# One order of pieces for all engines, or one order for each engine

### What does this kernel compute?

```python
x = x + attention(layernorm(x), ...)    # (16, 512, 128), 16 heads of 8
x = x + experts(layernorm(x), ...)      # 8 experts of 176, top 2, and a shared one of 352

# attention: k, q, v = short_conv(x @ W.T + b, taps of 4); k, q to unit length; v = silu(v)
# b = sigmoid(x @ Wbeta.T + bbeta) * k, and v is scaled in the same way; then chunk by chunk:
T = jnp.tril(Bi @ KiT, k=-1)
inv = jnp.linalg.inv(eyeC + T)
Ui = inv @ (Vi - Bi @ W_t)
W_new = W_t + KiT @ Ui
W_avg_new = coef1 * W_avg + coef2 * W_t + KiT @ (Ui * w_i)
O_i = Qi @ W_avg * a + Qi @ W_t * c + T_mat * (Qi @ KiT) @ Ui
```

### What does the change do?

The table becomes five, one for each engine, with numbers that count that engine's own list. A piece that an engine has no instructions for may be left out of its table. `PLACES["pe"]` has no `split`: there the piece held no instruction, only two waits of TensorE, for the first weights and for the scaled ones. The excerpt shows the numbers of some kinds; the others are renumbered likewise.

```diff
@@ -161,61 +161,118 @@
 PLACES = dict(
-    ln1=(0, 18, 37, 38),
-    xn1=(1, 26, 148, 276),
-    split=(2, 10, 15, 215, 216, 306),
...
-    prep=(3, 4, 6, 13, 16, 24, 36, 39, 52, 53, 54, 55, 60, 63, 64, 75, 76, 93, 94, 131, 141, 147, 161, 163, 165,
-    166, 186, 190, 198, 203, 213, 227, 242, 259, 265, 271, 277, 294, 311, 323, 348, 355, 362, 377, 398, 419, 429,
-    442, 469, 487, 491, 521),
-    warm=(5, 11, 12, 14, 19, 20, 21, 22, 23, 27, 28, 29, 30, 32, 35, 40, 41, 42, 46, 47, 49, 50, 56, 59, 61, 62, 65,
-    66, 69, 70, 77, 90, 97, 98, 99, 101, 108, 114, 115, 116, 119, 120, 134, 135, 136, 138, 195, 201, 209, 231, 249,
-    272),
-    carry=(7, 31, 113, 299),
-    conv=(9, 17, 80, 84, 204, 206, 382, 386),
...
-    convv=(34, 137, 287, 435),
-    inverse=(25, 110, 230, 412),
...
-    u=(139, 143, 146, 160, 170, 194, 200, 229, 236, 258, 264, 282, 290, 310, 331, 345, 414, 420, 425, 431, 439, 455,
-    461, 478, 535, 540, 544, 549, 561, 570, 579, 584),
-    w=(140, 144, 149, 162, 189, 199, 217, 233, 255, 261, 269, 286, 297, 320, 338, 395, 418, 423, 428, 434, 445, 457,
-    471, 499, 537, 542, 547, 554, 567, 575, 581),
-    S=(142, 232, 288, 344, 433, 480, 548, 591),
...
-    O=(219, 238, 319, 378, 456, 502, 580, 602),
...
-    oT=(260, 399, 527, 608),
-    xout=(263, 413, 532, 611),
...
-    ffn=(273, 281, 283, 284, 289, 293, 295, 302, 307, 308, 314, 321, 322, 326, 327, 330, 332, 333, 339, 342, 343,
-    347, 350, 351, 352, 358, 359, 360, 363, 365, 366, 368, 369, 396, 397, 407, 408, 417, 421, 424, 427, 432, 437,
-    438, 441, 443, 446, 447, 448, 449, 450, 451, 452, 458, 459, 460, 464, 465, 466, 467, 474, 475, 481, 482, 483,
-    484, 489, 490, 494, 495, 496, 497, 509, 518, 528, 529, 536, 538, 539, 543, 545, 551, 552, 553, 557, 559, 560,
-    565, 566, 568, 569, 571, 572, 573, 574, 576, 577, 578, 582, 583, 585, 586, 587, 588, 589, 592, 593, 594, 599,
-    600, 601, 605, 606, 607, 609, 615, 616, 617, 618, 619, 620, 621, 622, 623, 624, 625, 626, 627, 628, 629, 630,
-    631, 632, 633, 635, 636, 637, 638, 639, 640, 641, 642, 643, 644, 645, 646, 649, 650, 651, 652, 654, 655, 656,
-    657, 658, 659),
...
+    pe=dict(
+        prep=(0, 1, 2, 6, 7, 11, 21, 22, 25, 27, 30, 33, 34, 36, 37, 39, 43, 44, 47, 52, 60, 65, 69, 72, 76, 77,
+        81, 83, 87, 89, 93, 97, 110, 116, 121, 124, 127, 139, 144, 149, 158, 161, 166, 181, 187, 192, 199, 211,
+        241, 245, 250, 255),
+        warm=(3, 4, 5, 8, 9, 10, 12, 13, 14, 15, 16, 17, 18, 19, 20, 23, 24, 26, 28, 29, 31, 32, 35, 38, 40, 41,
+        42, 45, 46, 48, 49, 50, 51, 53, 54, 55, 56, 57, 58, 62, 84, 86, 90, 91, 94, 95, 96, 99, 100, 113, 114, 125),
+        S=(59, 101, 132, 160, 209, 242, 279, 313),
+        u=(61, 64, 67, 70, 73, 78, 82, 98, 109, 115, 119, 129, 133, 145, 157, 163, 193, 198, 202, 208, 212, 224,
+        232, 238, 263, 268, 272, 278, 283, 292, 301, 308),
...
+        Z=(74, 92, 108, 122, 137, 152, 176, 196, 213, 226, 251, 269, 282, 302, 318),
+        rep=(80, 103, 104, 105, 106, 107, 281, 319),
+        O=(88, 111, 150, 183, 225, 256, 303, 322),
+        oT=(118, 188, 260, 327),
+        xout=(120, 190, 262, 329),
+        ffn=(126, 128, 130, 134, 135, 136, 140, 141, 142, 143, 146, 147, 148, 153, 154, 155, 156, 162, 164, 165,
+        167, 168, 169, 170, 171, 172, 173, 174, 175, 177, 178, 179, 180, 184, 185, 186, 189, 191, 194, 197, 201,
+        203, 204, 206, 207, 214, 215, 217, 218, 219, 220, 221, 222, 223, 228, 229, 230, 231, 233, 234, 236, 237,
+        239, 240, 243, 244, 246, 247, 248, 249, 253, 254, 257, 258, 259, 261, 264, 266, 267, 271, 273, 274, 276,
+        277, 284, 285, 286, 288, 289, 290, 291, 293, 294, 295, 296, 298, 299, 300, 305, 306, 307, 309, 310, 311,
+        312, 314, 315, 316, 317, 320, 321, 323, 324, 325, 326, 328, 330, 331, 332, 333, 334, 335, 336, 337, 338,
+        339, 340, 341, 342, 343, 344, 345, 346, 347, 348, 349, 350, 351, 352, 353, 354, 355, 356, 357, 358, 359,
+        360, 361, 362, 363, 364, 365, 366, 367, 368, 369),
+    ),
...
+    act=dict(
+        ln1=(0, 13, 17, 20),
+        split=(1, 8, 14, 21, 26, 66),
+        prep=(2, 3, 4, 6, 9, 10, 11, 12, 18, 19, 22, 23, 24, 25, 27, 28, 29, 31, 33, 34, 35, 41, 45, 46, 48, 50,
+        51, 54, 55, 56, 60, 61, 62, 63, 74, 76, 78, 88, 94, 99, 106, 107, 113, 126, 135, 136, 137, 165, 179, 186,
+        189, 196),
+        conv=(5, 7, 30, 32, 57, 59, 130, 131),
+        inverse=(15, 36, 65, 139),
...
+    dve=dict(
+        ln1=(0, 18, 29, 30),
+        xn1=(1, 20, 94, 162),
+        carry=(2, 21, 88, 150),
+        split=(3, 4, 5, 6, 7, 8),
+        prep=(9, 10, 11, 12, 13, 14, 22, 23, 24, 25, 26, 27, 28, 35, 36, 37, 38, 39, 40, 67, 72, 73, 74, 75, 76,
+        77, 100, 101, 102, 103, 104, 105, 138, 143, 144, 145, 146, 147, 148, 179, 180, 181, 182, 183, 184, 250,
+        260, 261, 262, 263, 264, 265),
+        conv=(15, 16, 45, 50, 111, 113, 227, 231),
+        convv=(17, 69, 161, 266),
...
+        xout=(149, 247, 345, 405),
+        ln2=(151, 249, 346, 406),
+        xn2=(152, 251, 347, 407),
+        ffn=(154, 155, 156, 157, 163, 164, 166, 167, 170, 171, 173, 174, 176, 177, 187, 188, 189, 190, 196, 197,
...
+    pool=dict(
+        split=(0, 36, 37, 79, 80, 106),
+        bias=(38, 102, 103, 104),
+        mix=(39, 59, 81, 109),
+        values=(40, 71, 101, 126),
+        cross=(41, 42, 43, 44, 45, 46, 47, 48, 49, 50, 51, 52, 53, 54, 55, 60, 61, 62, 63, 64, 65, 66, 67, 68, 69,
+        70, 72, 73, 74, 75, 82, 83, 84, 85, 87, 88, 89, 90, 91, 92, 96, 97, 98, 99, 100, 111, 112, 113, 114, 115,
+        116, 117, 119, 120, 121, 122, 124, 125, 127, 128),
+        stage=(56, 78, 86, 105, 110, 169, 170, 214),
...
+    sp=dict(
+        rep=(0, 1, 4, 6, 8, 11, 12, 13),
+        spread=(2, 3, 5, 7, 9, 14, 15, 16),
+        store=(10, 17, 18, 19),
+    ),
 )
...
-def order():
+def order(who):
 
     items = []
-    for kind, places in PLACES.items():
+    for kind, places in PLACES[who].items():
         if kind in ("split", "warm"):
             instances = [(0, (kind, part)) for part in range(len(places))]
...
-ORDER = order()
-
-
-def steps(body):
-
-    for c, item in ORDER:
+ORDERS = {who: order(who) for who in PLACES}
+
+
+def steps(body, who):
+
+    for c, item in ORDERS[who]:
         body(Step(0, c), c, item)
 
 
...
-            steps(body)
+            steps(body, "pe")
...
```

More of the change, by code:

```diff
@@ L163 @@
 PLACES = dict(
-    ln1=(0, 18, 37, 38),
-    xn1=(1, 26, 148, 276),
-    split=(2, 10, 15, 215, 216, 306),
-    mix=(33, 150, 240, 313),
-    prep=(3, 4, 6, 13, 16, 24, 36, 39, 52, 53, 54, 55, 60, 63, 64, 75, 76, 93, 94, 131, 141, 147, 161, 163, 165,
-    166, 186, 190, 198, 203, 213, 227, 242, 259, 265, 271, 277, 294, 311, 323, 348, 355, 362, 377, 398, 419, 429,
-    442, 469, 487, 491, 521),
-    warm=(5, 11, 12, 14, 19, 20, 21, 22, 23, 27, 28, 29, 30, 32, 35, 40, 41, 42, 46, 47, 49, 50, 56, 59, 61, 62, 65,
@@ L180 @@
-    convv=(34, 137, 287, 435),
-    inverse=(25, 110, 230, 412),
-    solve=(43, 44, 45, 48, 57, 58, 71, 72, 73, 74, 81, 82, 88, 89, 91, 92, 95, 96, 103, 107, 109, 111, 118, 123,
[5 rows of a table removed]
[L188 to L191, removed]
-    u=(139, 143, 146, 160, 170, 194, 200, 229, 236, 258, 264, 282, 290, 310, 331, 345, 414, 420, 425, 431, 439, 455,
-    461, 478, 535, 540, 544, 549, 561, 570, 579, 584),
@@ L194 @@
-    w=(140, 144, 149, 162, 189, 199, 217, 233, 255, 261, 269, 286, 297, 320, 338, 395, 418, 423, 428, 434, 445, 457,
-    471, 499, 537, 542, 547, 554, 567, 575, 581),
-    S=(142, 232, 288, 344, 433, 480, 548, 591),
-    Z=(184, 210, 235, 257, 291, 316, 356, 426, 440, 479, 488, 546, 556, 562, 595),
-    rep=(179, 234, 246, 353, 430, 541, 555, 596),
-    spread=(196, 237, 334, 415, 463, 550, 564, 597),
-    O=(219, 238, 319, 378, 456, 502, 580, 602),
-    osquare=(239, 379, 503, 603),
-    osum=(244, 384, 504, 604),
@@ L203 @@
-    onorm=(256, 389, 511, 610),
-    oT=(260, 399, 527, 608),
-    xout=(263, 413, 532, 611),
-    ln2=(266, 416, 533, 612),
-    xn2=(267, 422, 534, 614),
-    store=(517, 634, 647, 648),
-    ffn=(273, 281, 283, 284, 289, 293, 295, 302, 307, 308, 314, 321, 322, 326, 327, 330, 332, 333, 339, 342, 343,
[7 rows of a table removed]
-    route=(340, 485, 590, 653),
-    bias=(8, 285, 477, 613),
+    pe=dict(
[7 more added lines that the diff above has]
+        232, 238, 263, 268, 272, 278, 283, 292, 301, 308),
+        w=(63, 66, 68, 71, 75, 79, 85, 102, 112, 117, 123, 131, 138, 151, 159, 182, 195, 200, 205, 210, 216, 227,
+        235, 252, 265, 270, 275, 280, 287, 297, 304),
+        Z=(74, 92, 108, 122, 137, 152, 176, 196, 213, 226, 251, 269, 282, 302, 318),
[4 more added lines that the diff above has]
+        ffn=(126, 128, 130, 134, 135, 136, 140, 141, 142, 143, 146, 147, 148, 153, 154, 155, 156, 162, 164, 165,
[7 rows of a table added]
+    ),
@@ new lines @@
+    act=dict(
[6 more added lines that the diff above has]
+        inverse=(15, 36, 65, 139),
+        silu=(16, 39, 85, 153),
```

(41 more changed lines are left out.)

### What did one profiled run look like?

How to read it: one execution, slowest core, us unless ns; L and a number is a source line. 1 busy time by engine, 2 the same in 40 slices (tenths; PEclk the granted TensorE clock), 3 DMA queues, 4 the chain that set the end, 5 groups by cost and what they waited for, 6 DMA issues and landing times.

```text
span 244.7 us, 6605 instructions; the slowest of 8 cores (241.8 to 244.7 us)
## 1 busy us (share of the span) xinstructions
PE 206.2 (84%) x2468; PEld 162.0 (66%) x2468; DVE 165.6 (68%) x461; ACT 141.2 (58%) x362; POOL 89.6 (37%) x150
## 2 busy tenths in 40 slices
PE   0298766798778896999999998999899999979891
PEld 0266524575345552788987686789678899859891
DVE  4346749897699967698998677899546471316533
ACT  2277244565456855985696573558676437375342
POOL 5133690008600397771000899610039401450000
PEclk9999998899999999999999999999999999999997
DMA  5994000000000000110200011020000000000000
GB/s 102 294 321 192 0 3 0 0 0 4 0 4 0 3 3 0 25 36 3 54 3 0 3 36 25 27 51 0 3 4 3 25 0 4 0 24 0 1 3 21
DMA packets 6720, 7.81 MB, mean 32 GB/s; under 512 B 2592, under 2 KB 5792, under 8 KB 6432
## 3 DMA queue, kind: packets, MB, share of 16 engines
q1 hardware_dynamic: 6688, 7.38, 11.0%
HBM read 6.07 MB, written 1.31 MB: 30 GB/s over the span
## 4 chain that ended last, share of the span: by engine, by line
PE 52%; DVE 18%; ACT 10%; issue 8%; DMA 5%; POOL 5%; SPq 2%; ACTq 0%; DVEq 0%; POOLq 0%
PE ps_f L554 6%; DVE tmp L1145 5%; PE ps_f L768 4%; DVE X L1147 4%; PE ps_f L555 4%; PE ps_f L556 4%; PE ps_f L758 4%; PE ps_f L754 3%; POOL G L1368 3%; PE ps_prep L597 3%; PE ps_a L627 3%; DMA c_all<-in_consts 3%; PE ps_b L610 2%; DVE cv L1094 2%; PE ps_w L636 2%
## 5 line engine op out<-in xcount | busy, mean ns | idle before, releaser
L554 PE MATMUL ps_f<-x2T_high,w_low 128*128 128x256 f32 (+1 forms) x106 | 34.8, 328 | 1.4 <-issue 1.4
L1145 DVE TENSOR_TENSOR tmp<-G,X 128x480 f32<-128x480 f32 (+14 forms) x60 | 29.4, 490 | 5.9 <-POOL G L1368 3.8
L555 PE MATMUL ps_f<-x2T_low,w_high 128*128 128x256 f32 (+1 forms) x106 | 29.8, 281 | 0.0
L556 PE MATMUL ps_f<-x2T_high,w_high 128*128 128x256 f32 (+1 forms) x106 | 29.7, 280 | 0.0
L1268 DVE TENSOR_TENSOR hid<-silu,ps_f 128x256 f32<-128x256 f32 x51 | 21.1, 418 | 11.5 <-ACT silu L966 8.9
L966 ACT ACTIVATE silu<-ps_f 128x256 f32<-128x256 f32 x51 | 19.4, 383 | 16.4 <-PE ps_f L556 15.6
L768 PE MATMUL ps_f<-c_all 128*128 128x256 f32 x104 | 28.5, 413 | 0.0
L1147 DVE TENSOR_TENSOR X<-X,tmp 128x480 f32<-128x480 f32 (+14 forms) x60 | 26.0, 433 | 1.4
L1368 POOL TENSOR_TENSOR G<-X,K 128x240 f32<-128x240 f32 (+14 forms) x60 | 24.8, 449 | 0.6
L1403 POOL TENSOR_TENSOR UF<-Uh 128x128 f32<-128x128 f32 x8 | 4.5, 561 | 52.3 <-ACT Uh L910 52.3
L554 PEld LDWEIGHTS ps_f<-x2T_high,w_low 128*128 128x128 f32 (+1 forms) x106 | 19.5, 184 | 5.7 <-issue 4.0
(11 more groups left out here) (194 smaller groups left out, 472.7 us busy)
## 6 DMA issues: line engine op xcount, KB each, us to landing
whole<-in_split SPq DMA_DIRECT2D x1, 1925.0 KB, 12.6
w_all<-in_weights SPq DMA_DIRECT2D x1, 1216.0 KB, 16.2
UX<-u_rows SPq DMA_DIRECT2D x16, 64.0 KB, 2.3
c_all<-in_consts SPq DMA_DIRECT2D x1, 516.0 KB, 13.6
u_rows<-KTb SPq DMA_DIRECT2D x2, 256.0 KB, 15.5
out_y<-x SPq DMA_DIRECT2D x4, 128.0 KB, 1.9
xin<-in_x SPq DMA_DIRECT2D x1, 384.0 KB, 14.5
c_all<-in_consts SPq DMA_DIRECT2D x1, 339.0 KB, 6.9
```

Source lines behind the costliest of these rows:

```text
L554: pe.matmul(o, lhs[1], rhs[0], start=True, stop=False)
L555: pe.matmul(o, lhs[0], rhs[1], start=False, stop=False)
L556: return pe.matmul(o, lhs[0], rhs[0], start=False, stop=True)
L1145: solve_chain.step(dve.tensor_tensor(tmp[:, :, :, 0:m], over(Ts, 1, 2), over(Xu[:, :, :, s], 3, m), ALU.mult))
```

### How fast was the old version?

| what | value |
|---|---|
| time, median of 3 runs | 246.48 us (246.17 to 247.55) |
| span of the profiled execution | 244.7 us, slowest of 8 cores (241.8 to 244.7) |
| TensorE (PE) matmul busy | 206.2 us, 84% of the span |
| VectorE (DVE) busy | 165.6 us, 68% |
| ScalarE (ACT) busy | 141.2 us, 58% |
| GpSimd (POOL) busy | 89.6 us, 37% |
| share of the chain that ended last | PE 52%, DVE 18%, ACT 10%, issue 8%, DMA 5%, POOL 5% |

### What was predicted before the run?

The prediction took TensorE as the limit from 100 us on and dependent small steps before, so only idle time could be won: 246.5 + 1.2 - 1.8 - 0.5 = 245.4 us, range 241.8 to 248.6.

### Did it help?

The kernel now needs 2.0% more time.

The change made the kernel slower: 251.55 us median (251.24 to 252.28, 4 runs) against 246.85 us (246.17 to 247.55, 4 runs), a ratio of 1.0203 with a 95% interval of 1.0172 to 1.0233. The loss is 4.7 us. Of the executions of a program on eight cores some fall into a slower state, in which the cores of one die take some per cent longer at a lower clock: ratios and intervals here use the others alone, medians use all.

A forecast was written before the change was run, and what follows sets the result against it.

The forecast's parts named there:

- From 100 us on TensorE is saturated: TensorE busy for all 20.00 us of 100 to 120 us, 15.93 and 15.79 in the two 20 us stretches before.
- hardly: Late part: hardly moves, as 111 expert pieces stand ahead of the last "O" on TensorE before and after.
- First preparation: Start of kernel: third warm piece delays v by 1.0 us, later root on ScalarE 0.3 us; together +1.2 us.
- Second preparation: From the norms to the first link: 10 warm pieces, not 14; eight matmuls fewer at 0.223 us, -1.8 us.
- Recurrence of the second stage: Second stage: last link after 18 expert pieces, not 21, scores before its first link; shorter waits, an estimated -0.5 us.
- The strongest way to a slower end: Six warm pieces (2.7 us) behind the first link, solve sets that link: 249.0 us; slower by over 0.5%: 0.27.

### Why was the prediction wrong?

**The main cause.** The loss is made in the first 91 us, ahead of the first residual, and not in the order of work that the chip then repeats. With own orders only there and the old single order behind, the kernel took 252.6 us against 246.5; with the old order there and own orders behind, it took 244.4 us, 2.1 us faster than before. In that early stretch TensorE's list has gaps that dummy matmuls fill, and the new lists move gaps and fillers. TensorE runs longer at half clock: the changed kernel was granted 0.967 to 0.976 of full clock on its eight cores, the kernel before 0.986 to 0.993, and the dummy matmuls and the products of the second preparation, which lie on the chain of waits, take twice as long in the drops. That the places of the dummy matmuls (the warm pieces) do this is shown by moving them alone in the old kernel: the drops at 30 to 35 and at 40 to 50 us came on all eight cores, and the time rose by 2.6 us to 249.0 us. That the lower clock costs time is shown inside one program. With only ScalarE, VectorE and GpSimd in own orders up to the first link, the kernel took 250.7 us; over its four executions the six cores at 0.993 took 242.2 to 243.1 us, as the kernel before does, and the fourteen at 0.973 or less took 246.3 to 249.3 us.

**What comes without a drop of the clock.** From the norms of the second preparation to the first link the changed kernel took 8.6 us instead of 7.3, on seven of eight cores, and at a granted clock of 1.00 on four of them. This is most likely a loss of the order itself. Apart from it, about a third of the delay is added behind the first link, with or without the clock: averaged over the cores the delay is 4.3 us at the first link and 6.5 us at the first residual.

**What stays open.** The share of the clock in the 4.7 us is not settled. The cores of the changed kernel were at half clock for 13.6 us on average, those of the kernel before for 5.4 (span x (1 - clock) x 2, all executions). At 0.48 us of span for each such us, the slope in the kernel with TensorE in the old order, that is 3.9 us; at 0.25 us, the slope among the cores of the changed kernel, where the correlation is only 0.31, it is 2.0 us. Both are estimates, of 5.1 us by which the mean span of a core grew. Two attempts to take the loss back by the dummy matmuls failed: with all of them in their old places the changed kernel took 251.7 us and had its drops elsewhere, some as late as 60 to 100 us; with five of them moved the drop at 30 to 35 us went and the kernel took 252.3 us. A drop is not always paid: with the old order up to 91 us, a core with 3.4 us of half clock at 25 to 30 us took 240.1 us and one without it 240.2 us. Nor does a drop follow a gap each time: seven cores of the changed kernel had one behind an idle time of TensorE of some 2.3 us, and the eighth, with the same idle time, had none there. What is lost between the first link and the first residual was not taken apart.

Point by point:

- *From 100 us on TensorE is saturated, so only early idle time can be won.* Right as a reading, and the late part moved more than "hardly": own orders from 91 us on gained 2.1 us.
- *First preparation, +1.2 us, for a dummy piece more ahead of v and a later root on ScalarE.* The direction was right, the size is partly luck. From the first transpose to the first solve piece it took 26.3 us against 24.6, 1.7 us more; but on the one core whose clock stayed at 1.00 until 35 us it took 24.9 us, 0.3 us more, so most of the rest goes with the clock, which the sum left out. One item was missed in it: on ScalarE the silu now stands between square roots, so the table is loaded again. The page's two more instructions are these loads, and the chain of the changed kernel passes the place of the second one. The timeline and the chain of waits of the changed kernel:

```profile
26.93 1.28 ACT L920 ACT_TABLE_LOAD   x1
```

```profile
49.26 0.42 ACT L903
...
50.56 0.47 ACT beta L903
```

- The load at 49.26 us lasts until 50.54, and the old kernel had none ahead of its second beta (48.76 us). The Trainium skill, "ScalarE: Activation LUTs", section "What ACT_TABLE_LOAD costs", gives about 1283 ns for the load itself at every change to another set; the 1.28 us of every such row here agrees.
- *Second preparation, -1.8 us: from the norms to the first link four dummy pieces fewer, eight matmuls at 0.223 us each.* This is the step that failed. It took the dummy pieces as pure length, and the stretch became 1.4 us longer, not 1.8 shorter: 8.6 us against 7.3. Ahead of the scale of k twelve matmuls fewer won 0.9 us and not 2.7, since TensorE then idled 1.80 us: ScalarE's root with its table load (1.28 us), VectorE's reciprocal (0.97 us) and ScalarE's squares (0.98 us) take that time anyway, and the dummies had only covered it. Behind the scale of k stand 12 dummy matmuls and not 8 (2.59 us against 1.73), and then the scores and the scale of q, which the old list had behind the first link (0.89 and 0.45 us). Together -0.9 + 0.9 + 1.3 = +1.3 us. VectorE alone would have held the first link back as long: the last solve piece started at 59.5 us instead of 55.4 and ended at 60.0, since the convolution of v, three operations over 1.88 us, had been put ahead of the last two pieces, and the first link started at 60.1.
- The sum also had no term for the clock, and ahead of these norms it matters: they started 2.2 us later. In the chain of the changed kernel the same kind of dummy matmul stands at half and at full clock, 0.415 us and then 0.216 us each:

```profile
45.14 2.49 PE ps_f L825 x6
...
56.30 2.59 PE ps_f L825 x12
```

- In all the first link started 3.5 us later, not 0.6 us earlier as +1.2 - 1.8 has it.
- The Trainium skill, "TensorE: Matmul & The Clock Gate", section "HAM oscillation — how this bites in real kernels", says that waits between groups of matmuls can send the array back to half rate again and again. The trace agrees in part: on the slowest core 2.27 us idle, then 0.66 at 30 to 35 us, and more drops behind it; on the fastest core, after 2.25 us idle in the same place, 1.00 at 30 to 35 us and 0.50 at 40 to 45.
- *Recurrence of the second stage, -0.5 us for shorter waits.* Wrong in sign. The first residual came 7.0 us later where the first link was 3.5 us late. Here a GpSimd cast of the weights (3.60 us for two) ran beside the last solve piece of the second stage and stretched its two operations to 1.58 and 1.51 us. Putting these pieces ahead shortened them to 0.43 and 0.33 us, but the next VectorE operation took 1.87 us instead, and the kernel 250.8 us.
- *The strongest way to a slower end, 249.0 us*, named the solve as what sets the first link; the trace has the end of the solve and TensorE's own list within 0.1 us of each other there. It priced the rest as additions only: the 1.2 us, and half of six dummy pieces behind the first link. The clock was in neither sum, and the time lies 2.6 us above it and 3.0 us above the range.

### What carries over to other kernels?

Where dummy matmuls hold TensorE's clock, their places are part of the schedule: a reordering of any engine moves the gaps that they have to fill, so the granted clock of the short stretches before and after is to be compared, core by core, before the order of real work is judged. A filler is worth its length only where TensorE's own list sets the time; here twelve matmuls fewer won 0.9 us of 2.7.

A new order can be cut at a piece and joined to the old one. Here the cut at 91 us showed in two runs where the loss is (252.6 us) and that the rest is a gain (244.4 us). But what the cut piles up is to be counted first: a cut at 56 us put thirteen dummy pieces in a row where the changed kernel has six, 5.61 us instead of 2.59, and its 252.8 us looked like the whole loss.

### What was not expected of the hardware?

- One program on eight cores, alike up to 19.0 us on two of them, got clocks from 0.968 to 0.993 and spans from 242.3 to 248.7 us. The time of the slowest core then hides what the order itself costs.
- Closing one gap did not remove half-clock time: with five dummy matmul pairs moved, the drop of 30 to 35 us went and those at 25 to 30 and at 40 to 50 us stayed or came.
- VectorE was held up beside GpSimd on operations from SBUF to SBUF: 1.58, 1.51 and 1.87 us instead of about 0.2 us beside a 128x768 operation of GpSimd, while a VectorE operation that reads PSUM took its usual 0.41 us in the same interval. GpSimd's operations did not get longer (1.80 us each), and each of the three long ones of VectorE ended about 0.1 us behind the end of one of them. The Trainium skill, "GPSIMD Engine Reference", section "1. Specifications", lists GpSimd's SBUF interfaces as shared with VectorE, with contention where VectorE has two SBUF inputs or runs in a mode of two ports. The first two rows agree, each with two inputs from SBUF. The third has one input, and no run here shows which mode it ran in.
